# A recommendation tower on one core: the field tables turned in 32-wide blocks by VectorE, and the last layers in two batches

## The chip, the cores and the metric

The kernel runs as one program on one core of a Trainium2 chip. The metric is the device time of one execution in microseconds. The kernel before took 891.64 us (median of three runs, 889.85 to 893.33). Five engines of the core work side by side, each through its own list of instructions: TensorE (PE) multiplies matrices, VectorE (DVE) and ScalarE (ACT) work on the results, GpSimd (POOL) works on tables in SBUF and issues some of the transfers, and SyncE (SP) issues the others. They meet only at semaphores: an engine that comes to a wait stands still, with all that is behind it in its list, until the counter is high enough.

## The reference

512 samples have 32 table entries each of 32 numbers, and 16 dense features. The entries go through two crossing layers, whose outputs, summed over the 32 numbers, feed three dense layers:

```python
e = jnp.stack([tbl_0[ids[:, 0]], ..., tbl_31[ids[:, 31]]], axis=1)     # (512, 32, 32)
for W in (filter_0, filter_1):                                         # 1024 and 4096 rows, 128 columns
    z = jnp.einsum('bhd,bmd->bhmd', x0, prev)                          # x0 = e, prev = e, then the layer before
    cur = relu(jnp.einsum('bpd,pn->bnd', z.reshape(b, h * m, d), W))
    prev = cur
    outs.append(cur)
z = jnp.sum(jnp.concatenate(outs, axis=1), axis=-1)                    # (512, 256)
h = jnp.concatenate([z, dense_ctx], axis=1)
h = jnp.maximum(h @ W_top1 + b_top1, 0.0)                              # 272 to 512
h = jnp.maximum(h @ W_top2 + b_top2, 0.0)                              # 512 to 256
y = h @ W_top3                                                         # 256 to 1
```

All is float32. The kernel reaches that precision with products of rounded halves (`high` and `low`) of each operand, three matmuls for one.

## The kernel before

The work is cut into 32 chunks: four blocks of 128 samples, and in each block eight groups of four of the 32 numbers. A chunk has 512 columns (4 numbers times 128 samples). In a loop over pairs of chunks, TensorE does the second crossing layer of chunk c and, between its matmuls, the first layer of chunk c+1, whose inputs are prepared by the other engines while the fields of chunk c+2 are turned and loaded. Each chunk is divided into 32 slots of three matmuls each, and constants at the head of the file say in which slot an engine does its side tasks for the chunks to come (`ACT_TURN`, `PE_TURN`, `ACT_TURNED`, `DVE_PAIR`, `PE_PRODUCT`, ...). The order is written out by hand; no scheduler moves anything.

The path of the fields of chunk c+2, which the change rebuilds:

- ScalarE copies 128 samples by 128 (32 fields times 4 numbers) out of `rows` into `turn_in` (line 474, slot 0).
- TensorE transposes `turn_in` into `turn_bank`, which is the PSUM bank of the first layer's result (`cur_bank`); so it first waits until VectorE has summed that bank (line 787, slot 4; the sum is line 641, slot 0).
- ScalarE copies the result to `turned` (line 479, slot 5).
- SyncE writes `turned` to DRAM in two transfers, 128 rows and then 64 rows of 512 bytes, the fields 0 to 15 twice (line 312), waits until both have landed, and loads it back spread out over the partitions: once for `x4` and five times for `shifts`, 256 KB each (line 320). SyncE's list goes on in this order, so the loads stand behind the wait for the writes.
- ScalarE copies `x4` into PSUM (line 486, slot 29), and VectorE multiplies it with the five shifts in the next chunk (`dve_pair`, line 622, slots 0, 4, 8 and 12).

From these products ScalarE rounds the high halves (line 496), GpSimd subtracts to get the low halves (`pair_low`, line 381), and TensorE multiplies in slots 17 to 24 (line 808).

The second layer's matmuls (line 870) fill one of four PSUM banks for VectorE and two for ScalarE in turn. VectorE multiplies by the field and adds up (line 762), eight instructions for each group of slots; ScalarE multiplies into `parts` (line 561). A bank is used again two groups later, and TensorE waits for the sums there (`mac`). GpSimd then adds up `parts`: first two adding transfers (line 358, behind the little instruction `mark` of line 355, which waits for both engines), then, when they have landed, an addition for each half (line 365) and one for both (line 372). In GpSimd's list the pair_lows of chunk c+1 follow that.

After the loop comes the end. The last two tiles of `parts` are summed by VectorE in two reductions (line 772), and two small instructions make the last block's row of sums `z2_rows` (lines 776 and 780), while GpSimd sums what is left of earlier tiles (lines 443 to 454). TensorE transposes the row (line 816), ScalarE copies it (line 592), and the three dense layers follow for all 512 samples: first layer, of which all but the last block's part is done before (lines 901, 902, 905, 911), second layer (917), third (922), with ScalarE's rectifying between them (596, 600). These multiply plain float32: the trace shows two records for each such matmul, one for each pass.

## Time and profile before

| | |
|---|---|
| profiled execution, its own time | 892.28 us |
| its span | 890.5 us |
| median of the three runs | 891.64 us |
| PE busy | 837.7 us (94%) |
| DVE busy | 763.7 us (86%) |
| ACT busy | 727.2 us (82%) |
| POOL busy | 663.0 us (74%) |
| L870, the second layer's matmuls, on the chain that ended last | 67% of the span |
| POOL, on that chain | 9% |

The profile is of one execution. The span runs from the first to the last instruction. "The chain that ended last" is followed back from the last instruction, at each step to what released it. Busy shares are averages over the whole span; a matmul's record is longer than the step to the next one, since matmuls overlap.

### The profile page before, as it was taken

Reading aid. Unit: us, or ns where it says so; the run is one execution under the profiler, and the core shown is the slowest. Engines: PE = TensorE matmul, PEld = TensorE weight load, DVE = VectorE, ACT = ScalarE, POOL = GpSimd, SP = SyncE. Lnnn points to the kernel's source line nnn. Section 1 sums busy time; section 2 is a strip of 40 time slices with the busy share of each in tenths; the row PEclk is TensorE's granted clock in tenths of the full one; section 3 lists DMA queues with packets and bytes.
Section 4 is the critical chain, followed back from the end, with each engine's and each line's share of the span. In section 5 each row is a group of like instructions: output and inputs, shape, how many; then the busy total and the mean of one; then the engine's idle time right before and its main releaser. Section 6 shows DMA issues by size and latency. Waiting matters only on the chain.

```text
span 890.5 us, 18079 instructions
## 1 busy us (share of the span) xinstructions
PE 837.7 (94%) x3607; PEld 669.2 (75%) x3607; DVE 763.7 (86%) x2394; ACT 727.2 (82%) x2418; POOL 663.0 (74%) x645
## 2 busy tenths in 40 slices
PE   0179999999999999999999999999999999999997
PEld 0158888888888788888888878888888888888873
DVE  4148989999988899999999999999999999999993
ACT  2257889998888899888888889888888989888872
POOL 7776898878787888878888888866666676666651
PEclk9999999999999999999999999999999999999999
DMA  7035776667667666667567656676577656665450
GB/s 195 13 91 123 173 167 147 147 128 156 152 149 165 161 155 148 132 146 160 145 158 173 157 139 136 140 166 144 146 169 169 150 144 128 138 159 145 79 95 0
DMA packets 59773, 124.40 MB, mean 140 GB/s; under 512 B 9377, under 2 KB 18145, under 8 KB 59746
## 3 DMA queue, kind: packets, MB, share of 16 engines
q0 software_dynamic: 22240, 68.17, 40.8%
q1 hardware_dynamic: 37506, 55.96, 19.7%
q14 instruction: 21, 0.17, 0.1%
q8 instruction: 6, 0.10, 0.0%
HBM read 54.99 MB, written 3.05 MB: 65 GB/s over the span
## 4 chain that ended last, share of the span: by engine, by line
PE 79%; POOL 9%; issue 4%; DVE 4%; DMA 2%; ACT 0%; SPq 0%; DVEq 0%; POOLq 0%; ACTq 0%
PE bank L870 67%; PE bank L808 10%; POOL rows L346 4%; DVE acc L762 2%; POOL pair_low L381 2%; POOL rows_next L396 1%; POOL parts L358 1%; PE bank L917 1%; POOL w_sb L365 1%; DMA parts<-parts 1%; PE bank L876 1%; DMA shifts<-x_scratch 1%; PE bank L787 0%; POOL half L365 0%; DVE acc L772 0%
## 5 line engine op out<-in xcount | busy, mean ns | idle before, releaser
L561 ACT ACTIVATE parts<-bank,x 128x128 f32<-128x128 f32 x2048 | 590.2, 380 | 99.0 <-PE bank L870 88.5
L762 DVE SCALAR_TENSOR_TENSOR acc<-bank,x,acc 128x128 f32<-128x128 f32 x1792 | 484.7, 341 | 45.0 <-PE bank L870 44.9
L870 PE MATMUL bank<-w_high,cur_high 128*128 128x512 f32 x1024 | 403.8, 394 | 3.2 <-DVE acc L762 2.4
L870 PE MATMUL bank<-w_low,cur_high 128*128 128x512 f32 x1024 | 399.9, 391 | 0.0
L870 PE MATMUL bank<-w_high,cur_low 128*128 128x512 f32 x992 | 388.6, 392 | 0.0
L870 PEld LDWEIGHTS bank<-w_high,cur_high 128*128 128x128 f32 x1024 | 192.6, 188 | 46.0 <-DVE acc L762 3.4
L870 PEld LDWEIGHTS bank<-w_low,cur_high 128*128 128x128 f32 x1024 | 192.7, 188 | 40.4
L870 PEld LDWEIGHTS bank<-w_high,cur_low 128*128 128x128 f32 x992 | 186.5, 188 | 40.6
L381 POOL TENSOR_TENSOR pair_low<-pair,pair_high 128x512 fp32r<-128x512 f32 x124 | 158.7, 1300 | 27.9 <-ACT pair_high L496 25.5
L365 POOL TENSOR_TENSOR half<-parts 128x512 f32<-128x512 f32 x64 | 82.8, 1294 | 93.0 <-DMA parts<-parts 92.9
L396 POOL DMA_INDIRECT rows_next<-table_dram,ids_next x96 | 98.0, 1021 | 30.6 <-issue 30.3
L358 POOL DMA_DIRECT2D parts<-parts x126 | 114.5, 1070 | 4.4 <-issue 4.3
L622 DVE TENSOR_TENSOR pair<-bank,shifts 128x512 f32<-128x512 f32 x124 | 84.2, 679 | 4.9 <-DMA shifts<-x_scratch 4.9
L365 POOL TENSOR_TENSOR w_sb<-parts 128x512 f32<-128x512 f32 x62 | 80.1, 1313 | 3.1 <-DMA parts<-parts 3.0
L496 ACT CAST pair_high<-pair 128x512 fp32r<-128x512 f32 x124 | 79.8, 644 | 2.0 <-DVE pair L622 2.0
L762 DVE SCALAR_TENSOR_TENSOR acc<-bank,x,parts 128x128 f32<-128x128 f32 x128 | 41.7, 346 | 16.0 <-PE bank L870 12.6
L808 PE MATMUL bank<-pair_high,w_low 128*128 128x512 f32 x124 | 49.2, 397 | 0.0
L808 PE MATMUL bank<-pair_high,w_high 128*128 128x512 f32 x124 | 48.9, 394 | 0.2
L808 PE MATMUL bank<-pair_low,w_high 128*128 128x512 f32 x124 | 49.0, 395 | 0.0
L822 PE MATMUL bank<-w_high 128*128 128x512 f32 x16 | 5.7, 531 | 40.9 <-DMA rows<-table_dram,ids_sb 40.9
L372 POOL TENSOR_TENSOR w_sb<-half 128x512 f32<-128x512 f32 x32 | 41.4, 1294 | 3.5
L346 POOL DMA_INDIRECT rows<-table_dram,ids_sb x32 | 34.4, 1074 | 12.1 <-issue 9.4
(92 smaller groups left out, 551.9 us busy)
## 6 DMA issues: line engine op xcount, KB each, us to landing
parts<-parts POOLq DMA_DIRECT2D x126, 512.0 KB, 6.1
shifts<-x_scratch SPq DMA_DIRECT2D x155, 256.0 KB, 3.9
x<-x_scratch SPq DMA_DIRECT2D x31, 256.0 KB, 2.9
x_scratch<-turned SPq DMA_DIRECT2D x31, 64.0 KB, 4.0
rows_next<-table_dram,ids_next POOLq DMA_INDIRECT x96
wt<-w_top_dram SPq DMA_DIRECT2D x2, 512.0 KB, 8.9
x_scratch<-turned SPq DMA_DIRECT2D x31, 32.0 KB, 3.9
rows<-table_dram,ids_sb POOLq DMA_INDIRECT x32, 2.4
```

The lines of the kernel that those rows point to most:

```text
L346: nc.gpsimd.indirect_dma_start(out=rows[:, 0, f, :], out_offset=None, in_=tables[f], in_offset=bass.IndirectOffsetOnAxis(ids_sb[:, 0, f:f ...
L358: nc.gpsimd.dma_start(parts[q][ab][:, 0:width], parts[q][ab][:, width:2 * width], accum_op=ALU.add).then_inc(added[ab], 16)
L365: nc.gpsimd.tensor_tensor(half[t // 2 % 2][:, t % 2, :], src[:, 0:512], src[:, 512:1024], ALU.add).then_inc(tree, 1)
L372: nc.gpsimd.tensor_tensor(left[:, t % DC:t % DC + 2, :, :].rearrange("p t l n -> p t (l n)"), half[t // 2 % 2][:, :, 0:256], half[t // 2 % ...
L381: nc.gpsimd.tensor_tensor(pair_low[step - 1][:], pair[step - 1], pair_high[step][:].bitcast(FP32), ALU.subtract).then_inc(pair_low_done, 1)
L396: nc.gpsimd.indirect_dma_start(out=rows_next[:, f, :], out_offset=None, in_=tables[f], in_offset=bass.IndirectOffsetOnAxis(ids_next[:, f:f ...
L496: nc.scalar.copy(pair_high[step][:], pair[step - 1]).then_inc(pair_high_done, 1)
L561: ins = nc.scalar.activation(parts[q][ab][:, at:at + N2], act_bank[ab][:, i * N2:(i + 1) * N2], ACT.Copy, scale=x0[u][:, h, 2 * q + ab:2 * ...
L622: nc.vector.tensor_tensor(dst[:], fields, shifted, ALU.mult).then_inc(paired, 1)
L762: nc.vector.scalar_tensor_tensor(out=dst, in0=dve_bank[e % 2 * 2 + ab][:, i * N2:(i + 1) * N2], scalar=x0[u][:, h, 2 * q + ab:2 * q + ab + ...
L808: ins = nc.tensor.matmul(cur_bank[:], filters, products, start=step == order[0] and i == 0, stop=step == order[-1] and i == len(terms) - 1)
L870: return nc.tensor.matmul(dst[:], cur_half[u][:, cols], w1_half[:, fields], **flags)
```

## The change

Four things are changed:

- **The turning.** VectorE transposes instead of TensorE, in blocks of 32 by 32 (line 650 of the new kernel, slot 8). ScalarE's copy out of PSUM is gone; a second copy of 64 columns brings the doubled fields into `turn_in`, which is 192 wide now. `turned` holds each 32-block transposed in its place, so four transfers of 32 partitions, in pieces of 128 bytes, put them in order in DRAM. The wait for `summed` is gone from the turning, as is the wait for `turned_ready` from TensorE's products.
- **The last layers** are done for the first three blocks of samples (384 columns) and then for the last (128 columns), in separate PSUM banks.
- **The last two tiles**: VectorE reduces the first, and GpSimd adds up the second in a tree of four additions, of 1024, 512, 256 and 128 columns.
- **The output** waits for two copies instead of one.

The core of the diff:

```diff
-ACT_TURN, PE_TURN, ACT_TURNED = 0, 4, 5
+ACT_TURN, DVE_TURN = 0, 8
+QUAD = 32
...
-        a1_bank, a2_bank, y_bank = [bank[4], bank[5], bank[7], dve_bank[0]], dve_bank[1:3], dve_bank[3]
+        a1_bank, last_a1_bank = [x4_bank] + act_bank + [dve_bank[0]], dve_bank[1:4] + [cur_bank]
+        a2_bank, last_a2_bank = [x4_bank, act_bank[0]], [dve_bank[0], act_bank[0]]
+        last_z2_bank = act_bank[1]
+        y_bank, last_y_bank = x4_bank, act_bank[1]
...
-                for first_field, fields in ((0, F), (F, SHIFTS)):
-                    if first_field > 0:
-                        wait(sp, paired, (c - 1) * STEPS)
-                    sp.dma_start(to[first_field:first_field + fields, :].rearrange("f (d b) -> (f d) b", d=DC),
-                                 turned[0:fields * DC, :]).then_inc(written, 16)
+                for b in range(0, P, QUAD):
+                    dst = bass.AP(to.tensor, to.offset + b, [[P, QUAD], [QUAD * P, (F + SHIFTS) * DC // QUAD], [1, QUAD]])
+                    sp.dma_start(dst, turned[b:b + QUAD, :].rearrange("i (k j) -> i k j", j=QUAD)).then_inc(written, 16)
...
+            pool.wait_ge(act_prod, PAIRS * (2 * EACH))
+            pool.wait_ge(mac, PAIRS * (2 * MACS))
+            last_tile, level1 = parts[CPAIRS - 1][1], half[0].rearrange("p t n -> p (t n)")
+            nc.gpsimd.tensor_tensor(level1, last_tile[:, 0:1024], last_tile[:, 1024:], ALU.add).then_inc(last_tree, 1)
+            pool.wait_ge(last_tree, 4)
+            nc.gpsimd.tensor_tensor(last_tile[:, 0:512], level1[:, 0:512], level1[:, 512:], ALU.add).then_inc(last_tree, 1)
...
         def act_turn(act, c):
-            nc.scalar.copy(turn_in[:].rearrange("p (f d) -> p f d", d=DC), rows_of(c)).then_inc(turn_ready, 1)
-
-        def act_turned(act, c):
-            act.wait_ge(transposed, c)
-            wait(act, written, (c - 1) * (WRITES * 16))
-            nc.scalar.copy(turned[:], turn_bank[:, 0:P]).then_inc(turned_ready, 1)
+            fields = turn_in[:].rearrange("p (f d) -> p f d", d=DC)
+            nc.scalar.copy(fields[:, 0:F, :], rows_of(c)).then_inc(turn_ready, 1)
+            nc.scalar.copy(fields[:, F:, :], rows_of(c)[:, 0:SHIFTS, :]).then_inc(turn_ready, 1)
...
+        def dve_turn(dve, c):
+
+            dve.wait_ge(turn_ready, 2 * c)
+            wait(dve, written, (c - 1) * (WRITES * 16))
+            nc.vector.transpose(turned[:], turn_in[:]).then_inc(turned_ready, 1)
...
             first_copy(F - LAST_TABLES, F - LAST_TABLES, F)
+            dve_turn(dve, 1)
...
+                            if slot == DVE_TURN and not last:
+                                dve_turn(dve, c + 2)
...
-            for ab in range(2):
-                nc.vector.tensor_reduce(last_totals[:, ab, :], parts[CPAIRS - 1][ab].rearrange("p (h n) -> p n h", n=N2),
-                                        mybir.AxisListType.X, ALU.add).then_inc(last_total, 1)
+            nc.vector.tensor_reduce(last_totals[:, 0, :], parts[CPAIRS - 1][0].rearrange("p (h n) -> p n h", n=N2),
+                                    mybir.AxisListType.X, ALU.add).then_inc(last_total, 1)
...
-            dve.wait_ge(last_total, 2)
+            dve.wait_ge(last_tree, 7)
...
-        def pe_turn(pe, c):
-            pe.wait_ge(turn_ready, c)
-            wait(pe, summed, c - 1)
-            nc.tensor.transpose(turn_bank[:, 0:P], turn_in[:], ident[:]).then_inc(transposed, 1)
-
...
+            for i in range(H1 // P):
+                nc.tensor.matmul(a1_bank[i][:, three], wt1[:, 1, i * P:(i + 1) * P], z2[:, three], start=False,
+                                 stop=True).then_inc(top_product, 1)
+            pe.wait_ge(mac, PAIRS * (2 * MACS))
+            for i in range(H1 // P):
+                top1_known(last_a1_bank[i][:, 0:P], i, last)
+            top2(a2_bank[0][:, three], 0, three, 0)
+            pe.wait_ge(z2_step, 4)
+            nc.tensor.transpose(last_z2_bank[:, 0:P], z2_rows[:, BLOCKS - 1, :], ident[:]).then_inc(z2_turned, 1)
+            top2(a2_bank[1][:, three], 1, three, 0)
...
+            top3(y_bank[0:1, three], three, H1 // P)
+            top2(last_a2_bank[0][:, 0:P], 0, last, THREE_PRODUCTS)
+            top2(last_a2_bank[1][:, 0:P], 1, last, THREE_PRODUCTS)
+            top3(last_y_bank[0:1, 0:P], last, THREE_PRODUCTS + H1 // P)
```

`top1_known` is the product with the first layer's sums and with the dense features; `top2` and `top3` are the second and third layer for a range of columns, with a wait for each rectified part.

On TensorE, around slot 4 of an early chunk, before; `bank4` and `bank5` are ScalarE's banks, `bank2` and `bank3` two of VectorE's:

```order
L870 MATMUL bank4<-w1_high,cur_high_0 128x512 [waits act_prod]
L870 MATMUL bank4<-w1_low,cur_high_0 128x512
L870 MATMUL bank4<-w1_high,cur_low_0 128x512
L787 MATMUL bank6<-ident,turn_in 128x128 [waits summed,turn_ready]
L870 MATMUL bank2<-w1_high,cur_high_0 128x512
L870 MATMUL bank2<-w1_low,cur_high_0 128x512
L870 MATMUL bank2<-w1_high,cur_low_0 128x512
```

and now:

```order
L891 MATMUL bank4<-w1_high,cur_high_0 128x512 [waits act_prod]
L891 MATMUL bank4<-w1_low,cur_high_0 128x512
L891 MATMUL bank4<-w1_high,cur_low_0 128x512
L891 MATMUL bank2<-w1_high,cur_high_0 128x512
L891 MATMUL bank2<-w1_low,cur_high_0 128x512
L891 MATMUL bank2<-w1_high,cur_low_0 128x512
```

The transposition and its two waits are gone; the matmuls follow each other.

On VectorE, around slot 8 of the second chunk of a loop turn, before; `acc` are the running sums, `pair_2` a product of the first layer, and REGISTER_ALU and ISA are steps of the engine's register arithmetic for a wait's value:

```order
L762 SCALAR_TENSOR_TENSOR acc<-bank3,x0_0,acc 128x128 [waits mac]
L254 REGISTER_ALU [waits x4_ready,loaded]
L622 TENSOR_TENSOR pair_2<-bank7,shifts_1 128x512 [waits multiplied]
L748 ISA
L759 REGISTER_ALU [waits for_dve]
L762 SCALAR_TENSOR_TENSOR acc<-bank0,x0_0,acc 128x128 [waits mac]
```

and now:

```order
L793 SCALAR_TENSOR_TENSOR acc<-bank3,x0_0,acc 128x128 [waits mac]
L648 ISA
L259 REGISTER_ALU [waits turn_ready]
L650 STREAM_TRANSPOSE turned<-turn_in 128x192 [waits written]
L259 REGISTER_ALU [waits x4_ready,loaded]
L644 TENSOR_TENSOR pair_2<-bank7,shifts_1 128x512 [waits multiplied]
L779 ISA
L790 REGISTER_ALU [waits for_dve]
L793 SCALAR_TENSOR_TENSOR acc<-bank0,x0_0,acc 128x128 [waits mac]
```

The transposition stands ahead of the product `pair_2` and all that follows, with a wait for ScalarE's copies and one for the transfers of the chunk before.

On TensorE, at the end of the program, before; `pair_1` holds the second layer's sums, `x4_0` the first layer's, `w1_sb` the rectified outputs:

```order
L905 MATMUL bank4<-pair_1,wt1 128x384 [waits z2_ready]
L905 MATMUL bank5<-pair_1,wt1 128x384
L905 MATMUL bank7<-pair_1,wt1 128x384
L905 MATMUL bank0<-pair_1,wt1 128x384
L816 MATMUL bank6<-ident,rows_next 128x128 [waits z2_step]
L911 MATMUL bank4<-pair_1,wt1 128x128 [waits z2_ready]
L911 MATMUL bank5<-pair_1,wt1 128x128
L911 MATMUL bank7<-pair_1,wt1 128x128
L911 MATMUL bank0<-pair_1,wt1 128x128
L917 MATMUL bank1<-w1_sb,wt2 128x512 [waits top_relu] x4
L917 MATMUL bank2<-w1_sb,wt2 128x512 x4
L922 MATMUL bank3<-w1_sb,wt3 1x512 [waits top_relu] x2
```

and now, from the sums of the second layer on:

```order
L923 MATMUL bank7<-w1_sb,wt2 128x384 [waits top_relu] x4
L951 MATMUL bank5<-ident,rows_next 128x128 [waits z2_step]
L923 MATMUL bank4<-w1_sb,wt2 128x384 [waits top_relu] x4
L955 MATMUL bank1<-pair_1,wt1 128x128 [waits z2_ready]
L955 MATMUL bank2<-pair_1,wt1 128x128
L955 MATMUL bank3<-pair_1,wt1 128x128
L955 MATMUL bank6<-pair_1,wt1 128x128
L930 MATMUL bank7<-w1_sb,wt3 1x384 [waits top_relu] x2
L923 MATMUL bank0<-w1_sb,wt2 128x128 [waits top_relu] x4
L923 MATMUL bank4<-w1_sb,wt2 128x128 [waits top_relu] x4
L930 MATMUL bank5<-w1_sb,wt3 1x128 [waits top_relu] x2
```

The transposition of the last block's sums now stands between two parts of the second dense layer.

## Rows read from the trace of the kernel before

**Rows 1.** Timeline of PE, chunks 14, 15: start us, us, engine line op out<-in.
```profile
417.45 0.39 PE L870 MATMUL bank<-w_high,cur_low 128*128 128x512 f32 x1
417.77 0.30 PE L787 MATMUL bank<-ident,turn_in 128*128 128x128 f32 x1
...
418.22 0.40 PE L870 MATMUL bank<-w_low,cur_high 128*128 128x512 f32 x1
...
425.97 0.39 PE L870 MATMUL bank<-w_high,cur_low 128*128 128x512 f32 x1
426.20 0.39 PE L870 MATMUL bank<-w_high,cur_high 128*128 128x512 f32 x1
...
431.04 0.39 PE L808 MATMUL bank<-pair_high,w_high 128*128 128x512 f32 x1
...
442.76 0.40 PE L870 MATMUL bank<-w_high,cur_low 128*128 128x512 f32 x1
...
443.34 0.39 PE L870 MATMUL bank<-w_low,cur_high 128*128 128x512 f32 x1
```

**Rows 2.** Timeline of DVE, chunk 14.
```profile
416.94 0.69 DVE L641 SCALAR_TENSOR_TENSOR sum<-bank,sum 128x512 f32 x1 [0.19 <-issue]
...
422.88 0.68 DVE L622 TENSOR_TENSOR pair<-bank,shifts 128x512 f32<-128x512 f32 x1
423.47 2.15 DVE L762 SCALAR_TENSOR_TENSOR acc<-bank,x,acc 128x128 f32<-128x128 f32 x8
425.54 0.67 DVE L622 TENSOR_TENSOR pair<-bank,shifts 128x512 f32<-128x512 f32 x1
```

**Rows 3.** Groups by line and shape: xcount | busy us, mean ns | idle before.
```profile
L701 DVE COPY parts<-rows 128x104 f32<-128x104 f32 x1 | 0.3, 261 | 10.2 <-DMA rows<-table_dram,ids_sb 10.2
```

**Rows 4.** Timeline of SyncE's queue, chunk 14.
```profile
420.90 1.65 SPq L312 DMA_DIRECT2D x_scratch<-turned  x2
425.31 0.53 SPq L320 DMA_DIRECT2D x<-x_scratch  x1
425.95 3.13 SPq L320 DMA_DIRECT2D shifts<-x_scratch  x5
```

**Rows 5.** Timeline of POOL, chunk 14.
```profile
427.92 2.55 POOL L381 TENSOR_TENSOR pair_low<-pair,pair_high 128x512 fp32r<-128x512 f32 x2
...
438.67 1.29 POOL L365 TENSOR_TENSOR half<-parts 128x512 f32<-128x512 f32 x1 [1.40 <-DMA parts<-parts]
```

**Rows 6.** Waits: engine line waited for: us in total, times, longest us.
```profile
POOL mark L355 <- DVE parts L762: 27.3, 25, 2.0
...
DVE pair L622 <- DMA shifts<-x_scratch: 4.9, 1, 4.9
```

**Rows 7.** Timeline of ACT at the start.
```profile
48.60 0.30 ACT L474 COPY turn_in<-rows 128x128 f32<-128x128 f32 x1 [20.85 <-POOL mark L431]
```

**Rows 8.** Timeline of SyncE's queue at the start.
```profile
51.56 0.92 SPq L312 DMA_DIRECT2D x_scratch<-turned  x2
53.79 0.56 SPq L320 DMA_DIRECT2D x<-x_scratch  x1
```

**Rows 9.** Timeline of all engines at the end.
```profile
867.70 7.25 DVE L772 TENSOR_REDUCE acc<-parts 128x128 f32<-128x2048 f32 x2
...
870.27 2.74 PE L905 MATMUL bank<-pair,wt 128*128 128x384 f32 x8
870.29 0.46 POOL L454 TENSOR_TENSOR w_sb<-w_sb 128x128 f32<-128x128 f32 x1
...
875.61 0.33 PE L816 MATMUL bank<-ident,rows_next 128*128 128x128 f32 x1 [2.59 <-DVE rows_next L780]
...
877.62 8.83 PE L917 MATMUL bank<-w_sb,wt 128*128 128x512 f32 x16 [0.17 <-ACT w_sb L596]
...
888.29 0.57 ACT L603 COPY pair<-bank 1x512 f32<-1x512 f32 x1 [1.12 <-PE bank L922]
```

**Rows 10.** Stretches: us, busy (x) of PE, PEld, DVE, ACT, POOL, PEclk, DMA.
```profile
877.60:881.10 3.50, 3.48 (x4) 1.48 (x5) 0.00 (x0) 1.70 (x3) 0.00 (x0) 0.51 0.00 0
```

103 lines of the change are left out of this document (56 added, 47 removed).

## Prediction

> **What bounds the kernel now.** I read the page first: the chain that ended last is mostly the second layer's matmuls, and TensorE is the busiest engine. Busy shares average over the whole program, so I then took the timeline of TensorE over two chunks in the middle. There the matmuls start every 0.23 us (425.97, 426.20) and nothing stands between them but the transposition [rows 1]. So TensorE itself is the bound of the loop, and the reader is to look at what breaks its step. From the matmul at 417.45 to the second one behind the transposition, at 418.22, are 0.77 us where two steps take 0.46: it costs 0.31. In the next chunk, from 442.76 to 443.34, it costs 0.12. The difference is a wait: VectorE's sum of the bank ends at 416.94 + 0.69 = 417.63 [rows 2], and the transposition starts 0.14 later [rows 1]. The two kinds alternate, so a pair of chunks loses 0.43 us. Last I read the start and the end, where other things bound: a load at the start [rows 6], and at the end VectorE's two reductions, then TensorE [rows 9].
>
> **The turning on TensorE and VectorE.** Of 31 transpositions one is at the start and 30 are in the loop, 15 pairs. If TensorE alone mattered, 15 x 0.43 = 6.4 us would go.
>
> But VectorE gets the work. The trace shows no block transposition, so I bound it. A copy of 104 columns takes 0.26 us [rows 3], a product of 512 takes 0.68 [rows 2]: 1.03 ns per column, and 192 columns come to 0.35. The next operation starts 0.09 before the one ahead of it ends (422.88 + 0.68 against 423.47 [rows 2]), so 0.26 is the lower end of the delay. The step from the 512-wide product to the next operation, 0.59, is the upper end, for an operation that handles each column more slowly or whose two waits hold it up. I take 0.30, near the row of like width, with a little for two more register steps. The Trainium skill (VectorE: DVE Perf Modes, The three transpose paths) gives 311 ns for a 128 by 128 bf16 transposition on this engine; no run here shows one, and by it the delay would be much the same.
>
> Who waits for VectorE? The matmul at 426.20 (slot 17) fills a bank whose sums must be finished [rows 1]; these are the eight instructions from 423.47, which end at 423.47 + 2.15 = 425.62 [rows 2]. That is 0.58 spare, of which a released matmul needs some 0.2 (0.14 in the case above, more for a wider weight load): 0.38. The transposition stands ahead of these sums, and TensorE comes earlier by what it no longer loses. Even chunk: 0.31 + 0.30 - 0.38 = 0.23 of waiting, 0.08 left as gain. Odd chunk: 0.12 + 0.30 - 0.38 = 0.04, 0.08 left. Together 0.16 per pair, 15 pairs: **2.4 us**. With the lower delay and all the spare usable the whole 6.4 stays. With the upper, TensorE waits 0.52 and 0.33 and loses 0.21 in each: 6.3 us slower.
>
> ScalarE trades one copy per chunk for a smaller one; it takes neither longer in sum nor stands on the path, so I cost it at nothing. If its second copy were late, VectorE's whole list would stand behind that wait; but the copies are in slot 0 and the wait in slot 8.
>
> **The writes.** Before, the first write is issued at 420.90 and the first load at 425.31 [rows 4]. Now the field is turned at about 422.88 + 0.35 = 423.23 [rows 2], and four writes are issued instead of two. Loads show 3.13 / 5 = 0.63 per issue [rows 4]; four take 2.5. At the start, where nothing else moves, the first load came 53.79 - 52.48 = 1.31 after the second write's issue had ended [rows 8]. So the load goes out at 423.2 + 2.5 + 1.3 = 427.0, 1.7 later. The next user of the loads has until the chunk's end, far away. What the late loads can hurt is the adding transfer behind them: GpSimd waits for its second half until 438.67 [rows 5], later by up to 1.7. What is spare there: `mark` waits for VectorE 27.3 / 25 = 1.1 us [rows 6], and the third low half is done at 427.92 + 1.27 = 429.2 [rows 5], 1.8 before TensorE's use at 431.04 [rows 1], of which 0.2 is needed. That makes 2.7 against 1.7: hidden, by 1.0.
>
> **The start.** VectorE waits 4.9 us for the first shifts [rows 6]. ScalarE's copy starts at 48.60 [rows 7]; with the second copy and the transposition the field is turned at about 49.5, and the first write goes out 2 us before 51.56 [rows 8]. Four issues and 1.3 us later, at 53.3, the load follows, 0.5 before 53.79. VectorE's other starting work is pushed back by up to a microsecond, but lies inside those 4.9. **0.5 us**; nothing if the writes are slow, 2 if the issues overlap.
>
> **The end.** VectorE's two reductions from 867.70 take 7.25 and are halved. GpSimd's tree cannot start before its older sums are done, 870.29 + 0.46 = 870.75 [rows 9]. A 128-column addition takes 0.46 [rows 9], one of 512 1.29 [rows 5]: 2.16 ns per column, so 1024, 512, 256 and 128 columns take 2.40 + 1.29 + 0.73 + 0.46 = 4.9, with 0.3 for the waits between: 875.95. VectorE's last addition and the hand-over take 0.4: TensorE can transpose at 876.35, **0.7 later** than at 875.61 [rows 9]. By then TensorE has work that was in line behind it before: a pass of 384 columns takes 2.74 / 8 = 0.34, so 128 columns 0.11. What is left after 876.35: transposition 0.15, eight passes of 384 (2.7), eight of 128 (0.9), four of 384 for the third layer (1.4), sixteen of 128 (1.8), then rectify and hand over 0.6, last product 0.5, copy 0.4: 8.5, so 884.8. Before, the last copy ended at 888.29 + 0.57 = 888.86 [rows 9]. That is 4.1 us. One term is left: before, TensorE stood 2.59 us ahead of the transposition [rows 9] and then ran 3.5 us at a granted clock of 0.51, the 1.2 GHz level [rows 10], which costs half of that, 1.7. Its first passes of the rest start near 866 and last some 9.6 (24 of 384 and 8 of 128 columns, and the dense features), so it stands under 1 us. I count the clock as full: **4.1 us**; 2.4 with the half clock.
>
> **Sum.** 2.4 + 0.5 + 4.1 = 7.0. The profiled execution's own time was 892.28; it becomes 885.3. The median of the runs was 0.64 lower, so the forecast is 884.6.
>
> **Rivals.**
> - *The whole step stays.* VectorE's delay falls into its waits for TensorE, and the start gains its 2 us: 6.4 + 2 + 4.1 = 12.5, 879.1. For it speaks that VectorE has idle time later in the chunk; against it that the waiting place lies ahead of that.
> - *VectorE becomes the bound.* With a delay of 0.45 TensorE waits 0.38 and 0.19 where it gained 0.31 and 0.12: 0.14 lost per pair, 2.1 in all, and 4.6 gained at start and end: 889.1. For it: two waits with computed values ahead of the transposition; against it: the narrow row [rows 3].
> - *The writes are slow, and the kernel with them.* Each 512-byte row becomes four pieces. If the 1.3 us behind the last issue doubles, the load is 3.0 late, 0.3 over the spare; if it trebles, 1.6 over. From 2.7 on, each microsecond is one in each of 29 chunks, since the adding transfer, GpSimd's sums and its low halves lie in one row. At 0.6 over: 17 us, so 892.28 + 17 - 7 - 0.6 = 901.7. For it: twice the issues, four times the pieces; against it: the writes carry only 96 KB against 1.5 MB of loads. The Trainium skill states a rule that speaks for this rival (DMA: Bandwidth & Descriptors, Specifications): below 512 B the engine reads, modifies and writes. No row of this trace shows a small piece written to DRAM, so its price is open.
> - *The turning is not what TensorE loses.* Then the middle gives nothing: 887.0. The 0.31 and 0.12 stand in the rows, so I give it little.
>
> **Chances.** Forecast 0.5; whole step 0.12; VectorE bound 0.2; slow writes 0.14; turning worthless 0.04. A measurement of this kernel tells about 0.5%, 4.5 us, from no change: faster is below 887.2, slower above 896.1. Faster: nearly all of the first two, a third of the third: 0.65. Slower: most of the slow writes: 0.12. Within: 0.23. The likeliest case alone spans 881 to 888. The range for 8 in 10 goes from 879, the whole step, to 892.5, which takes in VectorE as the bound up to a delay of about 0.55, and leaves out the slow writes.
>
> **What would show it.** Right: TensorE's step unbroken at slot 4, and a wait for VectorE's sums near slot 17 of 0.05 to 0.25 us; a block transposition of about 0.35; the first load of a chunk about 1.7 later in it; `mark` with less waiting; TensorE's last transposition 0.7 later against VectorE's last sum, and no half clock after it. Wrong: transpositions over 0.5 long, waits of TensorE for `pair_low` in most chunks (slow writes), or a last transposition that waits over 2 us with the half clock behind it.

## The result, and the profile after

The changed kernel takes 886.11 us (median of 10 runs, 884.72 to 888.15) against 890.48 for the kernel before in the same comparison (median of 10, of which the first three are those shown ahead of the prediction). The ratio is 0.9951, 95% interval 0.9941 to 0.9961: 4.4 us faster. The forecast was 884.6 with a range of 879.0 to 892.5.

The profiled execution of the changed kernel has a span of 883.7 us and an own time of 885.52; the one of before had 890.5 and 892.28. Their difference of 6.8 us is larger than that of the medians: the execution of before lies 1.8 above its median, the changed one 0.6 below. Why is told with the start below.

| stretch, in the two profiled executions | before | after | gained | forecast |
|---|---|---|---|---|
| to the second chunk's mark (line 876, now 897) | 86.61 | 83.65 | 3.0 | 0.5 |
| from the second chunk's mark to the last one's | 756.48 | 755.99 | 0.5 | 2.4 |
| from the last chunk's mark to the last copy's end | 45.78 | 42.44 | 3.3 | 4.1 |

"Mark" means the one matmul of each chunk that stands on a line of its own, the first with `cur_low`. These are four of the marks in the timeline of TensorE of the changed kernel (start us, us, engine, line, operation):

```profile
386.90 0.40 PE L897 MATMUL bank<-w_high,cur_low 128*128 128x512 f32 x1
...
413.52 0.39 PE L897 MATMUL bank<-w_high,cur_low 128*128 128x512 f32 x1
...
438.60 0.39 PE L897 MATMUL bank<-w_high,cur_low 128*128 128x512 f32 x1
...
463.54 0.39 PE L897 MATMUL bank<-w_high,cur_low 128*128 128x512 f32 x1
```

The chunk from 413.52 takes 25.08 and the one from 438.60 24.94; before, the same two took 25.26 and 25.09. That is the step of TensorE with the turning gone [rows 1]: 0.33 us for this pair, 0.27 on the average of five pairs later on (250.26 us for ten chunks instead of 251.61). But the chunk from 386.90 takes 26.62, where before it took 25.11. Something in it costs 1.5 us, and the sixth chunk loses as much (26.52 after 25.05). The list of waits of the changed kernel (engine, line, waited for: us in total, times, longest) shows three things that answer to [rows 6]:

```profile
PEld bank L891 <- DVE acc L793: 8.3, 31, 0.8
...
PEld bank L831 <- POOL pair_low L384: 4.6, 5, 1.3
POOL mark L358 <- DVE parts L793: 4.5, 6, 2.8
...
DVE pair L644 <- DMA shifts<-x_scratch: 2.5, 1, 2.5
```

TensorE's weight loads now wait 31 times for VectorE's sums, at slots 9 and 17 of the even chunks (the expectations below call them 8 and 16). GpSimd's `mark`, which waited 27.3 us for VectorE before, waits 4.5, of which 2.8 are one wait at the end: GpSimd's row of adding transfers, sums and low halves has nothing left over. And in five places TensorE's weight loads wait for `pair_low`, the longest time in the 6th and the 14th chunk. The one in the 14th, in the timeline of TensorE (in brackets the idle time before it):

```profile
402.69 0.40 PE L891 MATMUL bank<-w_high,cur_low 128*128 128x512 f32 x1
404.00 0.50 PE L831 MATMUL bank<-pair_high,w_high 128*128 128x512 f32 x1 [0.91 <-POOL pair_low L384]
```

On VectorE the transposition looks as it was estimated: a record of 0.37 us, and 0.29 from its start to the next (the timeline of VectorE, changed kernel, to be read beside [rows 2]):

```profile
421.43 0.37 DVE L650 STREAM_TRANSPOSE turned<-turn_in 128x192 f32<-128x192 f32 x1
421.72 0.65 DVE L644 TENSOR_TENSOR pair<-bank,shifts 128x512 f32<-128x512 f32 x1
422.30 2.14 DVE L793 SCALAR_TENSOR_TENSOR acc<-bank,x,acc 128x128 f32<-128x128 f32 x8
```

SyncE's queue in the same chunk answers to [rows 4]:

```profile
421.82 2.01 SPq L316 DMA_DIRECT2D x_scratch<-turned  x4
425.19 0.53 SPq L323 DMA_DIRECT2D x<-x_scratch  x1
```

The chunk began 1.44 us earlier than before, and the first load 0.12 earlier: within the chunk it is 1.3 later. The end answers to [rows 9] (the timelines of VectorE, GpSimd, TensorE and ScalarE):

```profile
865.59 3.75 DVE L802 TENSOR_REDUCE acc<-parts 128x128 f32<-128x2048 f32 x1
...
868.38 2.36 POOL L462 TENSOR_TENSOR half<-parts 128x1024 f32<-128x1024 f32 x1
...
873.79 0.33 PE L951 MATMUL bank<-ident,rows_next 128*128 128x128 f32 x1 [0.93 <-DVE rows_next L810]
...
881.83 0.25 ACT L625 COPY pair<-bank 1x128 f32<-1x128 f32 x1 [0.47 <-PE bank L930]
```

TensorE stands 0.93 us ahead of the transposition instead of 2.59, the granted clock stays at 1.00 from there on (0.51 before [rows 10]), and 8.29 us later the last copy ends; before, that took 13.26.

### The profile page after: what moved, and what is told of

Same layout as the page of the kernel before. It is cut to its first block, busy times and chain, and to the rows that moved or that the text cites. A ratio compares the mean times of both kernels' runs of the same rounds, so it can differ in the third digit from the quotient of the medians.

```text
span 883.7 us, 18098 instructions
## 1 busy us (share of the span) xinstructions
PE 832.3 (94%) x3608; PEld 666.6 (75%) x3608; DVE 770.4 (87%) x2424; ACT 724.8 (82%) x2425; POOL 665.0 (75%) x649
## 4 chain that ended last, share of the span: by engine, by line
PE 75%; POOL 12%; issue 5%; DMA 4%; DVE 3%; SPq 0%; POOLq 0%; ACT 0%; DVEq 0%
PE bank L891 64%; PE bank L831 10%; POOL rows L349 4%; POOL pair_low L384 3%; DMA parts<-parts 2%; DVE acc L793 2%; POOL w_sb L368 1%; POOL parts L361 1%; POOL rows_next L399 1%; PE bank L897 1%; DMA shifts<-x_scratch 1%; POOL w_sb L375 1%; PE bank L923 1%; POOL half L368 0%; SPq L323 0%
```

## Experiments

All medians are in us; each ratio is against runs of the kernel before that were taken beside it (medians of 890.28 to 890.69). The changed kernel stands at 886.11, ratio 0.9951.

### The turning alone, and the tail alone

The edit of each is one half of the change's diff: the first kernel has VectorE's turning with its writes, and the end of before; the second has the turning of before, and the two batches with GpSimd's tree.

> The turning in blocks with the tail of before. In the two profiles TensorE gains 3.1 us by the second chunk (no wait of 2.4 us for VectorE, no stretch at half clock), then 0.12 to 0.15 in each plain chunk, and loses 1.5 in each of the 6th and 14th chunks, where it waits 1.1 us for pair_low: 3.4 us in all. Theory: this holds in every execution, so 887.0 us by the median of before (890.5). Rival: the profile of before caught a bad start, which most executions don't have (its own time was 1.8 above the median): then the turning alone gives under 1 us, 889.5 to 890.5.

Measured: 891.38, ratio 1.0002 (0.9988 to 1.0016).

> The two batches and GpSimd's tree with the turning of before. Theory: 3.9 to 4.4 us faster (from TensorE's first product of the last layers to the last copy 19.2 us instead of 23.0), 886.3 us, with no stretch at half clock after the last transposition. Rival: without the turning VectorE and GpSimd reach the tail at other times, TensorE stands over 2 us before the transposition, the clock falls, and 1.7 us of it are lost: 888. By the medians alone (4.4 in all) one of the two halves, turning or tail, must give under 1 us.

Measured: 887.04, ratio 0.9959 (0.9946 to 0.9972). From the last chunk's mark to the end it takes 41.30 us instead of 45.78.

So the whole gain that can be measured is that of the tail, and the turning by VectorE gives nothing that can be told. The rival of the first expectation said so, and its reason holds in part. The profiled execution of before has two stretches at half clock, one near 65 us and one at the end [rows 10], and a mean granted clock of 0.996. Of the 48 executions of before that were taken beside these experiments, 22 have 0.996 as well (median 891.3 us), 22 have 0.998 (890.2) and four have 1.000 (889.1). So about half of them lack at least one of the two; which one, the mean doesn't tell. In the profiles the turning saves TensorE 2 to 3 us at the start, but that is against an execution with both; it also saves about a quarter of a microsecond in each plain pair of chunks. Three places take back what there is. In the profile of the turning alone, the 6th and the 14th chunk take 25.83 and 26.92 us; the stretch from the last chunk's mark to the end takes 47.08 us instead of 45.78; and TensorE runs at half clock near 51 us. The next experiments take these one by one.

### GpSimd's row: earlier writes, larger pieces, an earlier copy

Theory at this point: the adding transfer of a chunk's second half lies behind the loads, the loads wait for the writes, and the writes are late since VectorE turns in slot 8.

```diff
-ACT_TURN, DVE_TURN = 0, 8
+ACT_TURN, DVE_TURN = 0, 4
```

> The changed kernel with VectorE's transposition in slot 4 instead of 8, so that the writes and loads start some 2.6 us earlier in each chunk. Theory (the 1.1 us waits for pair_low in the 6th and 14th chunks come from late loads, behind which the adding transfer lies): these two waits fall to under 0.3 us, and the kernel becomes 2 to 3 us faster than the changed one, 883.5; the waits at slots 8 and 16 stay at 0.1 each. Rival (the waits come from small writes that disturb the transfers, or from GpSimd's own work, wherever the writes stand): no change, 886. Second rival: the copies are not ready in slot 4, VectorE waits, and each chunk loses 0.1 to 0.3: 889 to 894.

Measured: 888.52, ratio 0.9976 (0.9964 to 0.9988), 2.4 us slower than the changed kernel. The theory fell, and so did both rivals as they were put. The copies are ready in slot 4; but the 5th, 6th and 14th chunks (26.68, 26.82 and 25.99) are longer than plain ones, and the 4th takes 25.39. The queue of SyncE shows why earlier is not earlier:

```profile
423.44 3.97 SPq L316 DMA_DIRECT2D x_scratch<-turned  x4
430.49 0.53 SPq L323 DMA_DIRECT2D x<-x_scratch  x1
```

In this chunk the adding transfer was issued at 421.21. The four issues take 3.97 us instead of 2.01, and the first load comes 9.28 us after that issue; in the changed kernel it comes 8.72 after (425.19 - 416.47), before 8.35 (425.31 - 416.96). In the records of the packets the writes run in between those of the adding transfer, which takes 6.0 us instead of 5.6, and end 0.5 behind it. So what the loads wait for is the adding transfer ahead of the writes, and then the writes themselves.

The second kernel of this group gives the writes their old form, with everything else as in the changed one. It leaves out the putting in order of VectorE's blocks, so the fields in DRAM are not where the reference has them:

```diff
-        WRITES, LOADS = P // QUAD, STEPS
+        WRITES, LOADS = 2, STEPS
...
-                for b in range(0, P, QUAD):
-                    dst = bass.AP(to.tensor, to.offset + b, [[P, QUAD], [QUAD * P, (F + SHIFTS) * DC // QUAD], [1, QUAD]])
-                    sp.dma_start(dst, turned[b:b + QUAD, :].rearrange("i (k j) -> i k j", j=QUAD)).then_inc(written, 16)
+                for first_field, fields in ((0, F), (F, SHIFTS)):
+                    sp.dma_start(to[first_field:first_field + fields, :].rearrange("f (d b) -> (f d) b", d=DC),
+                                 turned[0:fields * DC, 0:P]).then_inc(written, 16)
```

> The changed kernel with the two writes of before (128 and 64 rows of 512 bytes) instead of four with pieces of 128 bytes; the fields land out of their places in DRAM, so the numbers behind them are wrong, while all instructions and sizes of the loads stay. Theory (GpSimd's adding transfers, the writes, the loads and GpSimd's sums form a row that takes 24.8 us a chunk in the changed kernel, against 24.9 to 25.1 for TensorE, so it has nothing left for the block's copy of rows): the writes last 0.56 us instead of 1.2 to 2.3, the first load comes 2.55 us behind the end of the first adding transfer instead of 3.0, the row takes 24.3, and the waits of 1.1 us for pair_low in the 6th and 14th chunks go: 2.5 to 3 us faster than the changed kernel, 883.3. Rival (the row is late because VectorE turns late, in slot 8): the waits stay, 886.

Measured: 883.59, ratio 0.9919 (0.9906 to 0.9932), 2.5 us faster than the changed kernel. The 6th and 14th chunks take 25.00 and 24.93: their waits are gone. In the queue of SyncE, and in the list of waits:

```profile
421.39 0.86 SPq L315 DMA_DIRECT2D x_scratch<-turned  x2
423.58 0.53 SPq L323 DMA_DIRECT2D x<-x_scratch  x1
```

```profile
POOL mark L358 <- DVE parts L793: 18.0, 20, 2.8
```

The load comes 8.41 us after the issue of the adding transfer (415.17), and `mark` waits for VectorE again: the row has slack. The packets say how large the price is. In the plain chunks between 100 and 560 us (15 of the changed kernel, 17 of before and of this one; medians) the writes of the changed kernel end 1.1 us behind the adding transfer (0.4 before, 0.76 here), and the first load's packets start 2.98 behind it (2.56; 2.60). From one adding transfer to the same one a chunk later are 24.8 us, with hardly any wait in it; before it was 25.07, of which `mark` waited mostly 0.8 to 1.0. TensorE's chunks are 24.9 to 25.1. So the row catches up 0.2 us in a chunk where it caught up some 0.9. A packet of 128 bytes takes 13 ns and one of 512 bytes 27: by the byte the small one costs almost twice as much, which is the side on which the rule of the Trainium skill lies that the prediction cited (DMA: Bandwidth & Descriptors, Specifications). Whether the size or the double number of issues counts for more, the run doesn't tell, since it undoes both.

At the two chunks that lose 1.5 us the price is larger than in the median. In the chunk ahead of the 14th the writes of the changed kernel last 2.25 us (0.56 before), and the first load's packets start 4.32 behind the adding transfer's. The loads then reach 2.6 us into the next adding transfer (0.7 before), and from the issue of that one (377.38) to GpSimd's addition (384.88) are 7.50 us, where the same stretch takes 5.38 before and 5.32 with the old writes. Ahead of the 6th it is 7.17 against 4.85 before.

The third kernel leaves the writes as they are and takes work out of the row at the place where it runs short. At the 6th and 14th chunk (and the 22nd, without the indices) GpSimd copies the next block's rows between its sums and the next `mark`. The copy is moved behind the issue of the adding transfers ahead:

```diff
                     add_halves(k * (tiles // 2) + t // 2, t // 2 % 2)
...
+                    if next_block and t + 1 == rows_at:
+                        pool.wait_ge(gathered, (k + 1) * (F * 16))
+                        nc.gpsimd.tensor_copy(
+                            rows[:, bass.ds(k + 1, 1), :, :].rearrange("p o f d -> p (o f d)"),
+                            rows_next[:].rearrange("p f d -> p (f d)")).then_inc(rows_ready, 1)
...
                     for s in (t, t + 1):
                         sum_parts(k * CPB + t // DC, k * (tiles // 2) + t // 2, s)
...
-                        if next_block and s == rows_at:
```

> The changed kernel with one thing moved on GpSimd: the copy of the next block's rows (1.03 us) and of its indices stands behind the issue of the second adding transfers, where GpSimd otherwise waits 5 us, instead of behind the sums. Theory (the row of GpSimd and its transfers is what is short in the 6th and 14th chunks, and the copy makes it so): the row of these chunks gets 1.3 us shorter, the waits for pair_low there fall from 1.1 to at most 0.3, and the kernel is 1.5 to 3 us faster than the changed one: 884. Rival (late loads alone, whatever GpSimd does): the waits stay, 886.

Measured: 884.42, ratio 0.9932 (0.992 to 0.9944), 1.7 us faster than the changed kernel. The 6th and 14th chunks take 25.00 and 25.03. GpSimd's timeline at the 14th, first of the changed kernel, then of this one:

```profile
377.38 1.85 POOL L361 DMA_DIRECT2D parts<-parts  x2
384.88 1.29 POOL L368 TENSOR_TENSOR half<-parts 128x512 f32<-128x512 f32 x1 [5.65 <-DMA parts<-parts]
...
388.73 1.29 POOL L375 TENSOR_TENSOR w_sb<-half 128x512 f32<-128x512 f32 x1
389.97 1.03 POOL L425 COPY rows<-rows_next 128x1024 f32 x1
...
391.41 0.19 POOL L358 TENSOR_TENSOR mark<-mark 128x1 f32<-128x1 f32 x1 [0.25 <-DVE acc L793]
```

```profile
378.27 1.86 POOL L361 DMA_DIRECT2D parts<-parts  x2
379.47 1.71 POOL L419 COPY rows<-rows_next 128x1024 f32 x1
...
385.87 1.29 POOL L368 TENSOR_TENSOR half<-parts 128x512 f32<-128x512 f32 x1 [4.54 <-DMA parts<-parts]
...
389.72 1.29 POOL L375 TENSOR_TENSOR w_sb<-half 128x512 f32<-128x512 f32 x1
390.98 0.19 POOL L358 TENSOR_TENSOR mark<-mark 128x1 f32<-128x1 f32 x1
```

From the start of the block's last sum to `mark` it was 2.68 us and is 1.26. The copy lies where GpSimd waits for its transfers anyway, and the adding transfer ahead is as late as in the changed kernel (7.60 us from its issue to the addition). So the row as a whole is what TensorE waits for in these two chunks: either a shorter write or a shorter list of GpSimd cures them. In this profile the 4th chunk takes 25.71 instead of 24.96; the kernel with three moves below, which has the same copy, doesn't show that (24.92).

### VectorE and GpSimd in each other's way in the last chunk

Without any work of the change in it, the last chunk became longer. VectorE's two sums for the first layer show it. The first fence is from the timelines of VectorE and GpSimd before, the second from those of the changed kernel:

```profile
850.09 3.83 POOL L365 TENSOR_TENSOR w_sb<-parts 128x512 f32<-128x512 f32 x2 [2.97 <-DMA parts<-parts]
...
850.13 1.21 DVE L737 TENSOR_TENSOR w_sb<-sum 128x1024 f32<-128x1024 f32 x1
```

```profile
846.56 1.28 POOL L368 TENSOR_TENSOR w_sb<-parts 128x512 f32<-128x512 f32 x1 [2.89 <-DMA parts<-parts]
...
846.68 2.25 DVE L768 TENSOR_TENSOR w_sb<-sum 128x1024 f32<-128x1024 f32 x1
```

Before, both start within 0.04 us; VectorE's sum takes 1.21 us and GpSimd's two additions 3.83, 1.3 more than the 2.54 of such a pair in the middle of the program. In the changed kernel GpSimd is 0.12 us ahead, its addition takes its usual 1.28, and VectorE's sum takes 2.25: it ends 1.1 after GpSimd's. One of the two waits for the other, whole. The Trainium skill has this rule (SBUF — State Buffer, SBUF: two separate sides): an operation of VectorE with two inputs in SBUF and one of GpSimd that reads SBUF exclude each other, and whichever starts first holds the other off until it is done. The rows agree that one waits for the other. Who goes first they leave open by some 0.05 us, since before GpSimd's record too starts earlier, by 0.04, and there it is GpSimd that waits. At the end of the changed kernel the same is seen once more: beside the tree's first addition VectorE's small sum of two inputs takes 1.43 us, 0.28 before, while its reductions, with one input, take 3.75 beside GpSimd's additions and 3.60 with GpSimd at rest.

```profile
869.46 1.43 DVE L806 SCALAR_TENSOR_TENSOR w_sb<-acc,w_sb 128x128 f32<-128x128 f32 x1
```

The test moves VectorE's two sums to slots in which GpSimd is between its additions:

```diff
-DVE_Z1_HALF, DVE_Z1, DVE_Z2, PE_Z2, ACT_Z2 = 8, 12, 16, 22, 25
+DVE_Z1_HALF, DVE_Z1, DVE_Z2, PE_Z2, ACT_Z2 = 4, 8, 16, 22, 25
```

> The changed kernel with VectorE's two sums for the first layer in slots 4 and 8 of the last chunk instead of 8 and 12. In the changed kernel these take 2.25 and 1.43 us where they took 1.21 and 1.12 before; each then lies beside an addition of GpSimd. Theory (the two engines exclude each other in such additions, and whichever starts later waits): in slots 4 and 8 GpSimd is between its additions, the two take 1.2 and 0.6 to 1.1 us, the last chunk's sums end 1.3 us earlier and the kernel with them: 884.8. Rival (the two are slower for another reason, or the last chunk's sums don't set the end): 886.

Measured: 884.73, ratio 0.9936 (0.9923 to 0.9949), 1.4 us faster than the changed kernel. From the last chunk's mark to the end it takes 40.47 us instead of 42.44. VectorE's timeline:

```profile
845.30 1.22 DVE L768 TENSOR_TENSOR w_sb<-sum 128x1024 f32<-128x1024 f32 x1
...
848.50 0.94 DVE L772 TENSOR_TENSOR x<-w_sb 128x512 f32<-128x512 f32 x1
```

### Who sums the last two tiles

VectorE reduces both tiles, as before; the two batches stay.

```diff
-            nc.vector.tensor_reduce(last_totals[:, 0, :], parts[CPAIRS - 1][0].rearrange("p (h n) -> p n h", n=N2),
-                                    mybir.AxisListType.X, ALU.add).then_inc(last_total, 1)
+            for ab in range(2):
+                nc.vector.tensor_reduce(last_totals[:, ab, :], parts[CPAIRS - 1][ab].rearrange("p (h n) -> p n h", n=N2),
+                                        mybir.AxisListType.X, ALU.add).then_inc(last_total, 1)
...
-            dve.wait_ge(last_tree, 7)
+            dve.wait_ge(last_total, 2)
```

> The changed kernel with both reductions of the last two tiles on VectorE again, as before; the two batches stay. Theory (the batches carry the tail's gain, the tree none): the reductions would end at 865.6 + 7.25 = 872.8 in the changed kernel's time, the transposition comes at 873.7 instead of 873.8: same time within 0.3 us, 886.1. Rival (halving VectorE's reductions is what gives): 2 to 4 us slower, 888 to 890.

Measured: 886.51, ratio 0.9957 (0.9944 to 0.997): no difference to the changed kernel that can be told. The two reductions take 7.31 us, and the last transposition comes 33.91 us after the last chunk's mark, 34.14 with the tree. The tail's gain is that of the two batches; GpSimd's tree gives nothing. How much of it is the clock, which with the two batches stays full, no run separates.

### The start and the clock

First, the loads of the start are held up by one more write, for which SyncE waits:

```diff
                 sp.wait_ge(written, c * (WRITES * 16))
+                if isinstance(c, int) and c == 1:
+                    sp.dma_start(x0_dram[0][0:F, :].rearrange("f (d b) -> (f d) b", d=DC),
+                                 turned[0:P, 0:P]).then_inc(extra, 16)
+                    sp.wait_ge(extra, 16)
```

> The changed kernel with one more write and a wait for it ahead of the first loads, once at the start: these loads come about 2 us later. Theory (the start gains through the clock too: before, TensorE stood 2.4 us for VectorE and then ran 3.4 us at half clock, which cost 1.7): TensorE stands 2.2 to 2.6 us in the first chunk, a stretch of 3.4 us at half clock follows, and the first chunk takes 29 instead of 25.3 us: 889.7. Rival (the clock falls for another reason): only the 2 us are lost, 888.

Measured: 887.16, ratio 0.9958 (0.9943 to 0.9973). Both theory and rival missed: the loads come 2.2 us later (54.81 instead of 52.62), but the kernel loses about 1.0, and TensorE doesn't stand for the shifts at all. In this profile its own work starts later, since it runs at half clock near 51 us already. So what the standing of 2.4 us did to the clock before stays untested by this run.

It pointed to another place. VectorE's first transposition stands ahead of the copies for which TensorE waits at the start, so TensorE begins its transpositions 0.6 to 0.9 us later after its idle products. This is the stretch table (busy us of each engine, then PEclk) of the turning alone, and then of the changed kernel:

```profile
51.00:54.00 3.00, 3.00 (x16) 3.00 (x15) 1.87 (x3) 2.37 (x5) 2.39 (x3) 0.50 0.30 39
```

```profile
51.00:54.00 3.00, 3.00 (x20) 2.21 (x19) 2.62 (x5) 2.09 (x5) 2.39 (x3) 1.00 0.30 42
```

The granted clock is 0.50, the 1.2 GHz level, in the first and full in the second. From the last gathered copy to the second chunk's mark it is 36.1 to 37.5 us in the seven profiles with such a stretch and 16 idle products, and 35.1 and 34.8 in the two without; with the turning of before 38.3 and 38.1, with half clock later, near 65 us. So against a start like that of these two, with half clock near 65 us, the turning gains 3.2 us, of which 1.1 to 2.6 are lost again in an execution where the clock falls early. What an execution of before without that stretch takes, no profile shows. The profile of the changed kernel caught one where it didn't: a part of why the two profiled executions differ by more than the medians.

```diff
-WARM_UP = 16
+WARM_UP = 20
```

> The changed kernel with 20 instead of 16 of TensorE's idle products at the start. VectorE's first transposition stands ahead of the copies that TensorE waits for, so TensorE starts its work 8.7 to 9.0 us after the start of its idle products, not 8.1. In six of eight profiles with the turning by VectorE a stretch at half clock of 3 to 7.5 us follows at 49 to 57 us, in none of the two with the turning by TensorE. Theory (the longer standing is what lets the clock fall there, and costs 1.3 to 2.3 us in most executions): with four more idle products the stretch goes, from the last gathered copy to the second chunk's first product it is 35 us instead of 36 to 37.4, and the median falls by 1 to 1.5 to 884.8. Rival (the clock falls by chance, whatever stands ahead): 886, with such stretches as before.

Measured: 885.40, ratio 0.9946 (0.9933 to 0.996): 0.7 us less than the changed kernel's median, within the uncertainty. Its profile has no such stretch (34.6 us from the last copy to the mark). One of the two later kernels with 20 idle products has one. The mean granted clock of each execution tells more than the medians: it is 1.000 in all four profiles of kernels with VectorE's turning and the two batches that have no stretch at half clock, and 0.998 or 0.996 in the seven that have one. Of all executions of such kernels, it is 1.000 in 10 of 14 with 20 idle products (the two later kernels included) and in 16 of 55 with 16. So with four more products the fall is rarer, where the theory had it gone. What lets the clock fall in one execution and not in another stays open.

### VectorE's spare

The transposition is made twice, once into a place that nobody reads:

```diff
+            unused = w0_t[:].rearrange("p s n -> p (s n)")[:, N1:N1 + DC * (F + SHIFTS)]
+            nc.vector.transpose(unused, turn_in[:])
             nc.vector.transpose(turned[:], turn_in[:]).then_inc(turned_ready, 1)
```

> The changed kernel with VectorE's transposition made twice (the first into an unused place), so its 0.30 us step comes twice. The prediction's step: in the even chunks VectorE has no spare left (TensorE waits 0.09 at slot 8 and 0.10 at slot 16), in the odd ones some 0.2. Theory: even chunks become 0.30 longer, odd ones 0.1 to 0.2, 0.45 for a pair, 6.5 us in 15 pairs, of which the 6th and 14th chunks give back up to 2 (GpSimd's row has more time): 890 to 892. Rival (VectorE has room, the waits at slots 8 and 16 come from elsewhere): less than 0.1 in each chunk, 886 to 888.

Measured: 891.37, ratio 1.0009 (1.0000 to 1.0019), 5.3 us slower than the changed kernel. The list of waits:

```profile
PEld bank L893 <- DVE acc L795: 16.2, 45, 0.8
```

Plain chunks take 25.37 and 25.15 instead of 25.1 and 24.95: 0.45 more for a pair, and all of it is TensorE's wait at slot 17 for VectorE's sums (0.24 in an even chunk, 0.05 to 0.15 in an odd one, and 0.1 in its weight loads). VectorE has hardly any room left: of the 0.60 that a pair of second transpositions takes from it, three quarters come out as TensorE's time.

### The moves together

The earlier copy, the two sums in slots 4 and 8, and 20 idle products:

> The changed kernel with three moves together: GpSimd's copy of the next block's rows earlier, VectorE's two sums for the first layer in slots 4 and 8 of the last chunk, and 20 idle products at the start. Alone the first gave 1.7 us and the second 1.4 against the changed kernel's median of 886.1. Theory (different places, so they add): with 1.2 for the third, 881.8. Rival (a stretch saved at one place is lost to the row of GpSimd at the block's ends, chunks 9, 10 and 19): 883 to 884.

Measured: 880.32, ratio 0.9891 (0.9877 to 0.9905). It beats both kernels: 10 us less than before, 5.8 less than the changed one. The expectation was 881.8, 1.5 more, and the three measured alone add up to 2 us less gain. All four executions have a mean granted clock of 1.000, where most of the changed kernel's have less; that would explain a part of the 2 us, which no run tests. Its page begins

```profile
span 878.6 us, 18106 instructions
```

The last experiment adds a fourth move: VectorE reduces the first tile and half of the second, GpSimd adds up the other half.

```diff
-            nc.gpsimd.tensor_tensor(level1, last_tile[:, 0:1024], last_tile[:, 1024:], ALU.add).then_inc(last_tree, 1)
+            nc.gpsimd.tensor_tensor(level1[:, 0:512], last_tile[:, 1024:1536], last_tile[:, 1536:],
+                                    ALU.add).then_inc(last_tree, 1)
...
+            nc.vector.tensor_reduce(first_half, parts[CPAIRS - 1][1][:, 0:1024].rearrange("p (h n) -> p n h", n=N2),
+                                    mybir.AxisListType.X, ALU.add).then_inc(last_total, 1)
```

> The three moves, and the last two tiles shared otherwise: VectorE reduces the first tile and half of the second, GpSimd adds up the other half (512, 256 and 128 columns). Theory: GpSimd ends 2.4 us earlier, VectorE 1.9 us later in its reductions, the last transposition comes when TensorE is ready for it, and the 0.9 us for which TensorE stands ahead of it go: 0.6 to 0.9 us faster than the three moves, 881.0. Rival (the two engines hinder each other in the last additions): no gain, or up to 1 us lost.

Measured: 880.17, ratio 0.9884 (0.9869 to 0.9899): not to be told from the three moves. In the profile the aim is reached, TensorE's last transposition waits for nothing:

```profile
869.04 0.27 PE L955 MATMUL bank<-ident,rows_next 128*128 128x128 f32 x1
```

and the stretch from the last mark to the end is 39.64 us instead of 40.50. This execution had half clock at the start (0.50 from 51 to 53 us), which takes as much back. The other three have a mean clock of 1.000 and a median of 879.7, against 880.3 of the four with three moves: the way that was expected, but too few and too scattered (879.2 to 881.0) to say so.

## Why the prediction came out as it did

The forecast of 884.6 missed the median by 1.5 us, with the right sign and within its range. The gain was forecast at 7.0 us and is 4.4; the time is nearer than that because the median of before is 1.2 lower in this comparison than in the three runs that the forecast started from. Its terms did not come out as they were summed.

- **TensorE's step in the loop: right in its mechanism, too small.** The turning is gone from TensorE and a smaller wait for VectorE stands in its place. Forecast were 0.23 of waiting in an even chunk and 0.04 in an odd one, near slot 17, and 0.16 gained for a pair. The trace has 0.06 at slot 9 and 0.08 to 0.10 at slot 17 in even chunks, none in odd ones, and 0.27 gained for a plain pair. Without the 6th and 14th chunks the stretch from the second mark to the last gains 3.5, where 2.4 were counted. VectorE's delay was 0.30 in the forecast and 0.29 in the trace. The spare was read too small: 0.38, with 0.2 set aside for the release of a matmul, where these waits leave 0.46 in an even chunk (0.31 + 0.29 - 0.14). With a second transposition it is used up, as the forecast's way of counting says.
- **The writes "hidden, by 1.0": the step that failed.** They were weighed against the spare of one plain chunk (chunk 14 of the trace, counted from 0) and found to lie within it. The rows used were right, but the spare is not the same in each chunk: where GpSimd copies the next block's rows, the row of the changed kernel takes 27.6 and 27.9 us instead of 24.8 (25.4 and 25.9 before), and only what it has saved up in the chunks before can pay for that. The copy was there before; what is new in these two rows are the 2.1 to 2.3 us by which the adding transfer ahead of it comes late. With the longer writes the row also catches up only 0.2 us in a plain chunk, instead of 0.9. The 6th and 14th chunks lose 1.5 each, 3.0 in all. The rival "the writes are slow" had this mechanism, but charged it to each of 29 chunks above 2.7 us, not to two of them below. The lateness itself was mis-told too: the writes start behind the adding transfer's packets with either turning; what is new is that they last longer.
- **The start: 0.5 forecast, 0.6 to 3.4 by the profiles.** Both profiles with the turning of before have the stretch near 65 us, which about half of the executions may lack, so the usual gain is smaller. "The other starting work lies inside those 4.9" holds for VectorE alone. The four issues took 1.79 us instead of the forecast 2.5 (two took 0.92 before [rows 8]), the shifts came 1.5 us earlier, and TensorE no longer stood 2.4 us and ran at half clock near 65. Against that, VectorE's transposition ahead of the copies holds TensorE up, and in most profiles the clock then falls early.
- **The end: right in its steps, with one smaller than forecast.** GpSimd's tree took 5.02 us from its start to its end (4.9 and 0.3 for waits were forecast), TensorE stood 0.93 ("under 1"), the clock stayed full, and from the transposition to the end are 8.29 (8.5). From the start of VectorE's last reductions to the transposition are 8.20 us instead of 7.91, 0.3 later where 0.7 was forecast. With the turning of before the tail gains 4.48 in the profile and 3.65 by the medians, where 4.1 were forecast. That GpSimd's tree is worth nothing follows from the forecast's own figures (0.7 us later than VectorE alone); the run shows it.
- **A term that the forecast lacks.** With the turning the last chunk's sums end 1.3 us later, since VectorE's two large sums fall beside GpSimd's additions. The two shifted against each other by less than 0.1 us.

In sum: start, loop and tail were forecast with 0.5, 2.4 and 4.1; by the medians the tail gives 3.65 and the turning, with all that it moves, nothing. That the forecast lies near the result is in part luck: the gain that it missed in TensorE's step and at the start, and the losses that it missed in GpSimd's row, the early clock and the last chunk, largely cancel.

## What to carry to other kernels

Measure the spare of a hidden chain over a whole period, at the place where the chain is longest, not in one plain turn: a wait that shrinks from 27 us to 4.5 in the list of waits was the sign here that a second engine had become the bound. Where an operation is taken from the busiest engine and given to another, count what the other one does in the rare turns, at block ends and in the last chunk. And let two engines that exclude each other take their large additions at different times, the one on the path first.

## What was not expected of the hardware

- VectorE's sum of two inputs in SBUF takes 1.21 us or 2.25 for 1024 columns, depending on whether it starts within 0.04 us of GpSimd's addition or 0.12 us behind it; a reduction with one input takes nearly the same time beside GpSimd's additions (3.75 against 3.60).
- Four writes whose first is issued 2.2 us behind an adding transfer's issue take 3.97 us to issue, and 2.01 when it comes 5.4 us behind; that transfer takes 0.4 us longer with the early ones, and the loads start no earlier against its end (2.93 us, 2.98 with the later writes).
- The clock at the start fell to 0.50 in eight of twelve profiles with the turning by VectorE, in stretches of 3.4 to 6.8 us, with 8.7 to 9.2 us from the start of TensorE's idle products to its transpositions instead of 8.1, though the four without the fall have 8.8 to 9.0 as well; kernels with the same instructions at the start showed it in one execution and not in another.
